# A recurrent mixer and a routed attention layer: a new order of steps, with weight lows, bank owners and logits redone

### What does this kernel compute?

```python
u = x @ Wi.T + bi;  g = sigmoid(x @ Wg.T + bg)
h_t = g_t * h_(t-1) + (1 - g_t) * u_t                   # scan over 1024 tokens
x = layernorm(x + h @ Wo.T + bo)
logits = normalized(x) @ normalized(sim) - sigmoid(gates)      # 8 experts
m = (logits > 0); where none is active: the top two experts
q, k, v = (einsum('tc,ecd,te->td', x, w, m) for w in (q_proj, k_proj, v_proj))   # D = 128
attn = softmax(causal(q @ k.T / sqrt(128))) @ v
final = einsum('td,edc,te->tc', attn, o_proj, m * softmax(masked relu(logits)))
out = layernorm(x + final)
```

### Which lines change?

Four things. All steps in `STEPS` are put in another order, with the same steps. The lows of all half weights are made on VectorE, in one instruction that also scales, and ScalarE no longer scales the raw weights in place. The first q, k, v product of each unit stands in the table of bank owners, in place of hand-written waits. And the four parts of a router logit (high and low of tokens and of the matrix) are accumulated in PSUM by six passes of 8 columns for a token tile, where four passes of 16 and 8 columns left two sums that VectorE added.

```diff
-POOL_LOWS = (1, 2, 3, 4, 5)
...
@@ bank_use
+    elif name == "qkv" and args[1] == 0 and CHUNKS[args[0]][1] == 0:
+        bank, signal = args[2], "vt_ready" if args[2] == 2 else "qk_split"
...
@@ low_made
-            at = 3 * part + n
-            if at in POOL_LOWS:
-                return "w_lows_by_gpsimd", POOL_LOWS.index(at) + 1
-            return "w_lows_by_vector", sum(d not in POOL_LOWS for d in range(at + 1))
+            return "w_lows", 3 * part + n + 1
...
@@ TensorE: logits
-                    dst = bank_of("logits", c)[:, j * 2 * E:(j + 1) * 2 * E]
                     at = slice(tok.start + j * P, tok.start + (j + 1) * P)
-                    for n, (s, k) in enumerate(((0, 0), (0, 1), (1, 0), (1, 1))):
-                        w = 2 * E if s == 0 else E
-                        r = pe.matmul(dst[:, 0:w], lhsT=x1t[:, u % X1T_RING, s * KC + k, at], rhs=sn[:, k, 0:w], start=n == 0, stop=n == 3)
+                    pairs = [p for k in range(KC) for p in split(
+                        lambda s: x1t[:, u % X1T_RING, s * KC + k, at], lambda s: sn[:, k, s * E:(s + 1) * E])]
+                    r = passes(bank_of("logits", c)[:, j * E:(j + 1) * E], pairs)
...
@@ TensorE: qkv
-                if c == 0 and e == 0:
-                    bank_read(pe, *(("gate", 2, 0), ("gate", 2, 1), ("spread", 3))[o])
                 wait(pe, "xm_ready", E * c + e + 1)
                 if e == 0 and tok.start == 0:
-                    if o < 2:
-                        wait(pe, "qk_split", 2 * (u - 1) + o + 1)
-                    else:
-                        wait(pe, "vt_ready", u)
+                    bank_ready(pe, ("qkv", c, e, o))
...
@@ ScalarE: w_high
-                r = act.activation(wqkv[:, 0, n, :, :, :].rearrange("p e k d -> p (e k d)")[:, half], raw[n][:, half], ACT.Copy, scale=UP)
-                if 3 * part + n in POOL_LOWS:
-                    r = act.activation(raw[n][:, half], raw[n][:, half], ACT.Copy, scale=UP)
-                r.then_inc(sem("qkv_high"), 1)
+                act.activation(wqkv[:, 0, n, :, :, :].rearrange("p e k d -> p (e k d)")[:, half], raw[n][:, half],
+                               ACT.Copy, scale=UP).then_inc(sem("qkv_high"), 1)
...
@@ VectorE: w_low
-                if 3 * part + n in POOL_LOWS:
-                    return
                 dve.wait_ge(sem("qkv_high"), 3 * part + n + 1)
                 high, low = (wqkv[:, s, n, :, :, :].rearrange("p e k d -> p (e k d)")[:, half] for s in range(2))
-                dve.scalar_tensor_tensor(low, raw[n][:, half], UP, high, ALU.mult, ALU.subtract).then_inc(sem(low_made(n, part)[0]), 1)
+                dve.scalar_tensor_tensor(low, raw[n][:, half], UP, high, ALU.mult, ALU.subtract).then_inc(sem("w_lows"), 1)
...
@@ VectorE: route_mask
-                dve.reduce_sum(scaled, bank_of("logits", c)[:, 0:n * 2 * E].rearrange("p (t s e) -> p t e s", t=n, s=2),
-                               AX.X).then_inc(free_signal("logits", c), 1)
+                wait(dve, "norm_step", 3 * c + 3)
+                dve.tensor_tensor(logit, bank_of("logits", c)[:, 0:n * E].rearrange("p (t e) -> p t e", t=n),
+                                  rnorm[:, 2, 0:n].unsqueeze(2).to_broadcast(per_tile), ALU.mult).then_inc(free_signal("logits", c), 1)
                 bank_read(dve, "logits", c)
-                wait(dve, "norm_step", 3 * c + 3)
-                dve.tensor_tensor(logit, scaled, rnorm[:, 2, 0:n].unsqueeze(2).to_broadcast(per_tile), ALU.mult).then_inc(sem("mask_step"), 1)
...
@@ GpSimd: w_low is gone
-            def w_low(n, part):
-                if n == 3 or 3 * part + n not in POOL_LOWS:
-                    return
-                half = slice(part * 1024, (part + 1) * 1024)
-                pool.wait_ge(sem("qkv_high"), 3 * part + n + 1)
-                high, low = (wqkv[:, s, n, :, :, :].rearrange("p e k d -> p (e k d)")[:, half] for s in range(2))
-                pool.tensor_tensor(low, raw[n][:, half], high, ALU.subtract).then_inc(sem(low_made(n, part)[0]), 1)
...
@@ STEPS, from the mask of chunk 0 to its first products
-x1_turn 0 0 | x_bias 1 | x1_turn 0 1 | inp 2 0 | h_split 1 1 | w_high 1 0 | logits 0 | gate 2 1 | route_mask 0 | w_low 1 0 |
-x1_sum 1 0 | tanh 2 1 | scan_in 2 0 | mask_turn 0 | x_bias 2 | x1_add 1 0 | spread 0 | spread 1 | spread 2 | spread 3 |
-inp 2 1 | mask 0 0 | mask 0 1 | w_high 2 0 | ln 1
-qkv 0 0 0 | mask 0 2
-qkv 0 1 0 | mask 0 3
-qkv 0 2 0 | mask 0 4 | w_high 0 1 | scan_in 2 1
+    x1_turn 0 1 | logits 0 | h_split 1 0 | h_split 1 1 | w_high 0 0 | w_high 1 0 | w_high 2 0 | x_bias 2 | tanh 2 0 |
+    route_mask 0 | w_low 0 0 | gate 2 0 | w_high 0 1 | x1_sum 1 0 | w_low 1 0 | mask_turn 0 | gate 2 1 | x1_add 1 0 |
+    spread 0 | spread 1 | mask 0 0 | mask 0 1 | mask 0 2 | ln 1 | spread 2 | spread 3 | inp 2 0 | inp 2 1
+qkv 0 0 0 | w_low 2 0
+qkv 0 0 2
+qkv 0 1 2 | w_low 0 1 | tanh 2 1 | scan_in 2 0
...
```

More of the change, by code:

```diff
@@ L62 @@
 STEPS = """
[L63 to L67, removed]
@@ L68 @@
-w_high 0 0 | gate 2 0 | scan_in 1 1 | ln 0 | w_low 0 0 | ln_apply 0 | scan 1 1 | norm_root 0 | h_split 1 0 | tanh 2 0 |
-x1_turn 0 0 | x_bias 1 | x1_turn 0 1 | inp 2 0 | h_split 1 1 | w_high 1 0 | logits 0 | gate 2 1 | route_mask 0 | w_low 1 0 |
-x1_sum 1 0 | tanh 2 1 | scan_in 2 0 | mask_turn 0 | x_bias 2 | x1_add 1 0 | spread 0 | spread 1 | spread 2 | spread 3 |
-inp 2 1 | mask 0 0 | mask 0 1 | w_high 2 0 | ln 1
-# under the products of q, k and v of chunk 0
-qkv 0 0 0 | mask 0 2
-qkv 0 1 0 | mask 0 3
@@ L75 @@
-qkv 0 2 0 | mask 0 4 | w_high 0 1 | scan_in 2 1
[L76 to L80, removed]
+w_prep 1 | x_split 0 0 | x_split 0 1 | w_prep 0 | biases | tanh 0 0 | gate 0 0 | gate 0 1 | scan_in 0 0 | sim_square |
+    inp 0 0 | scan 0 0 | x_split 1 0 | x_split 1 1 | sim_sum | tanh 0 1 | scan_in 0 1 | inp 0 1 | gate 1 0 | h_split 0 0 |
+    gate 1 1 | inp 1 0 | inp 1 1 | sim_norm 0 | scan 0 1 | tanh 1 0 | w_prep 2 | x_bias 0 | x_bias 1 | h_split 0 1 |
+    x1_sum 0 0 | x_split 2 0 | scan_in 1 0 | x1_add 0 0 | sim_norm 1 | ln 0 | sim_norm 2 | sim_norm 3 | gates_tanh |
+    tanh 1 1 | scan_in 1 1 | sim_norm 4 | ln_apply 0 | scan 1 0 | scan 1 1 | norm_root 0 | x1_turn 0 0 | x_split 2 1 |
+    x1_turn 0 1 | logits 0 | h_split 1 0 | h_split 1 1 | w_high 0 0 | w_high 1 0 | w_high 2 0 | x_bias 2 | tanh 2 0 |
+    route_mask 0 | w_low 0 0 | gate 2 0 | w_high 0 1 | x1_sum 1 0 | w_low 1 0 | mask_turn 0 | gate 2 1 | x1_add 1 0 |
+    spread 0 | spread 1 | mask 0 0 | mask 0 1 | mask 0 2 | ln 1 | spread 2 | spread 3 | inp 2 0 | inp 2 1
@@ L81 @@
+qkv 0 0 0 | w_low 2 0
 qkv 0 0 2
-qkv 0 1 2 | route_mask 1 | w_high 2 1
-qkv 0 2 2 | w_low 1 1 | x_load 3
+qkv 0 1 2 | w_low 0 1 | tanh 2 1 | scan_in 2 0
+qkv 0 0 1
+qkv 0 1 1 | mask 0 3
+qkv 0 2 2
 qkv 0 3 2
[L85 to L99, removed]
+qkv 0 1 0 | scan_in 2 1 | w_high 1 1 | mask 0 4
+qkv 0 2 1
+qkv 0 3 1 | w_low 1 1
+qkv 0 4 1 | scan 2 0 | scan 2 1 | ln_apply 1 | h_split 2 0 | h_split 2 1 | x_load 3 | norm_root 1
+qkv 0 2 0 | w_high 2 1
+qkv 0 3 0 | x1_turn 1 0
@@ L100 @@
+qkv 0 4 0 | x1_turn 1 1 | x1_sum 2 0 | logits 1 | mask 0 5 | mask 0 6
+qkv 0 5 0
+qkv 0 6 0 | w_low 2 1 | route_mask 1 | x_split 3 0
+qkv 0 5 1
+qkv 0 6 1
+qkv 0 4 2
+qkv 0 5 2 | mask_turn 1 | x_split 3 1
+qkv 0 6 2 | x1_sum 2 1 | gate 3 0 | inp 3 0 | x1_add 2 0 | mask 0 7
+qkv 0 7 0
+qkv 0 7 2 | x1_add 2 1 | mask_load 1 0 | mask 1 0 | mask 1 1 | tanh 3 0 | mask_load 1 1 | mask_load 1 2 | ln 2
+qkv 1 0 0
+qkv 1 1 0
+qkv 0 7 1
 qkv 1 0 1
-qkv 1 0 2 | x1_turn 2 1
-qkv 1 1 0
-qkv 1 1 1 | route_soft 0
+qkv 1 1 1 | route_max 0 | mask 1 2 | mask 1 3 | scan_in 3 0 | ln_apply 2
@@ L104 @@
+qkv 1 0 2
+qkv 1 2 1 | scan 3 0
+qkv 1 2 0
 qkv 1 1 2
[L105 to L109, removed]
+qkv 1 2 2
+qkv 1 3 1 | mask 1 4 | x1_turn 2 0 | x1_turn 2 1
 qkv 1 3 2
-qkv 1 4 0
+qkv 1 3 0 | norm_root 2
+qkv 1 4 0 | mask 1 5 | logits 2
 qkv 1 4 1
[L113 to L116, removed]
@@ L117 @@
-qkv 1 6 0 | h_split 3 1
-qkv 1 6 1
-qkv 1 6 2
[L120 to L136, removed]
-qkv 2 4 1
-qkv 2 4 2 | weigh 0 | mask_turn 3 | mask_load 3 0 | mask_load 3 1 | mask_load 3 2 | mask_load 3 3 | mask 2 6 | o_proj 0 0 0 |
-    o_proj 0 0 1 | gate 4 0 | o_proj 0 0 2 | tanh 4 0 | o_proj 0 0 3
-qkv 2 5 0 | mask 2 7 | inp 4 0 | mask 3 0
@@ L141 @@
[L141 to L160, removed]
@@ L161 @@
-qkv 3 3 2 | route_mask 4
-qkv 3 4 0
[L163 to L194, removed]
@@ L195 @@
-qkv 4 4 2 | p_turn 1 4 1 | tile_end 1 2 | score 1 6 | p_turn 1 5 0 | fin 0 4 4
-qkv 4 5 2
[L197 to L202, removed]
+qkv 1 5 1 | mask_load 1 3 | mask 1 6
@@ new lines @@
+qkv 1 6 1 | mask 1 7
+qkv 1 4 2 | gate 3 1 | route_soft 0 | route_mask 2 | route_max 1 | tanh 3 1 | inp 3 1 | mask_turn 2 | scan_in 3 1 |
+    mask_load 2 0
+qkv 1 5 2 | scan 3 1 | h_split 3 0
+qkv 1 5 0
+qkv 1 6 0
+qkv 1 7 0
+qkv 1 7 1
+qkv 1 6 2
+qkv 1 7 2 | h_split 3 1 | qkv_out 0 0 | qkv_out 0 1 | qkv_out 0 2 | x1_sum 3 0 | w_high 3 0 | mask 2 0 | score 0 0 |
```

(106 more changed lines are left out.)

14 lines of the change are left out of this document (8 added, 6 removed).

### What does the profiler show before the change?

How to read it: one execution, slowest core, us unless ns; L and a number is a source line. 1 busy time by engine, 2 the same in 40 slices (tenths; PEclk the granted TensorE clock), 3 DMA queues, 4 the chain that set the end, 5 groups by cost and what they waited for, 6 DMA issues and landing times.

```text
span 293.0 us, 4505 instructions; the slowest of 8 cores (286.5 to 293.0 us)
## 1 busy us (share of the span) xinstructions
PE 265.1 (90%) x1562; PEld 180.6 (62%) x1562; DVE 223.1 (76%) x487; ACT 110.4 (38%) x227; POOL 90.9 (31%) x115
## 2 busy tenths in 40 slices
PE   6693868779999999999999999999999999998990
...
DVE  3288999987995989867978759477896447767785
...
POOL 4366727503400070022410130002331233331475
PEclk9579768959999999999999999999999999999996
...
GB/s 113 199 204 287 293 37 0 75 20 55 0 1 34 184 1 2 0 105 42 1 2 0 0 2 0 48 99 0 1 0 2 0 0 2 20 51 75 73 20 54
DMA packets 12886, 15.41 MB, mean 53 GB/s; under 512 B 1472, under 2 KB 9024, under 8 KB 12864
## 3 DMA queue, kind: packets, MB, share of 16 engines
...
## 4 chain that ended last, share of the span: by engine, by line
PE 72%; DVE 17%; issue 2%; POOL 1%; ACT 0%; POOLq 0%; DVEq 0%
PE banks L537 66%; DVE x L1000 3%; PE banks L673 3%; DVE xm L1118 2%; DVE x L1180 1%; PE banks L589 1%; DVE hbuf L960 1%; DVE rt L1047 1%; DVE vbuf L1051 1%; DVE vbuf L1052 1%; PE banks L621 1%; DVE rt L1045 1%; DVE negmax L1138 1%; DVE st L982 1%; PE banks L605 1%
## 5 line engine op out<-in xcount | busy, mean ns | idle before, releaser
L537 PE MATMUL banks<-xm,wqkv 128*128 128x512 f16 (+1 forms) x720 | 138.0, 343 | 0.3 <-DVE xm L1118 0.3
L537 PEld LDWEIGHTS banks<-xm,wqkv 128*128 128x128 f16 x720 | 69.2, 100 | 52.2 <-issue 6.8
L1288 POOL TENSOR_TENSOR side<-side,tmp 128x256 f32<-128x256 f32 x48 | 38.0, 792 | 124.0 <-ACT tmp L867 121.2
L537 PE MATMUL banks<-wo_e,a 128*128 128x512 f32 x192 | 55.1, 421 | 0.0
L537 PEld LDWEIGHTS banks<-wo_e,a 128*128 128x128 f32 x192 | 35.4, 189 | 9.1
L1118 DVE TENSOR_TENSOR xm<-x1t,mk 128x2048 f16<-128x2048 f16 (+1 forms) x40 | 39.6, 1018 | 0.1
L1180 DVE SCALAR_TENSOR_TENSOR x<-banks,cw,x 128x256 f32<-128x256 f32 x64 | 30.8, 482 | 11.2 <-PE banks L537 8.4
L537 PE MATMUL banks<-xh,wr 128*128 128x512 f32 (+1 forms) x80 | 26.8, 426 | 3.8 <-DVE xl L933 2.4
L867 ACT ACTIVATE tmp<-banks,cw 128x256 f32<-128x256 f32 x48 | 20.6, 471 | 13.0 <-issue 12.6
L835 ACT ACTIVATE pt<-banks 128x512 f16<-128x512 f32 (+3 forms) x24 | 11.8, 490 | 33.7 <-PE banks L673 33.7
L1145 DVE TENSOR_TENSOR pt<-banks,pt 128x512 f16<-128x512 f32 (+3 forms) x24 | 13.3, 554 | 10.9 <-ACT pt L835 10.4
...
## 6 DMA issues: line engine op xcount, KB each, us to landing
...
```

What stands on the lines that cost most here:

```text
L537: r = pe.matmul(dst, lhsT=w, rhs=m, start=first and n == 0, stop=last and n == len(pairs) - 1)
L1288: pool.tensor_tensor(side[:, j % 2, :], side[:, j % 2, :], tmp[:, n % TMP_RING, :], ALU.add).then_inc(sem("side_added"), 1)
```

### What were the times without the change?

| what | before |
|---|---|
| time, median of 3 (lowest to highest) | 294.72 us (294.18 to 296.13) |
| time of that execution beside its span | the median of the runs, 294.72 us, beside a span of 293.0 us on the slowest core |
| spans of the eight cores | 286.5 to 293.0 us |
| TensorE busy | 265.1 us (90%) |
| VectorE busy | 223.1 us (76%) |
| ScalarE busy | 110.4 us (38%) |
| GpSimd busy | 90.9 us (31%) |
| TensorE busy in 0-10, 10-20, 20-30, 30-40 us | 10.00, 8.29, 4.87, 6.08 us |
| TensorE busy in 40-50, 50-60, 60-80 us | 9.14, 7.06, 18.75 us |
| granted TensorE clock in those seven stretches | 0.92, 0.57, 0.95, 0.84, 0.70, 0.98, 0.84 |
| TensorE busy in 80-260 us | 179.6 us, clock 1.00 |
| TensorE busy in 260-270, 270-280, 280-293 us | 8.86, 10.00, 6.09 us |
| first and last q/k/v product | 44.2 and 265 us |

### Faster or slower?

Faster: a run takes 3.4% less time than it did.

The changed kernel takes 284.54 us (median of 4 runs, 284.36 to 285.24); the kernel before takes 294.68 us beside it. The ratio is 0.966, with a 95% interval of 0.963 to 0.970: 10.1 us, or 3.4%, faster.

A forecast was written before the change was run, and what follows sets the result against it. The prediction took TensorE's own work to bound the kernel from about 65 to 265 us, and mainly waits for VectorE ahead of that. Its sum was 294.7 - 3 - 1 + 3 - 4, about 290 us; it predicted 290.3, range 286.0 to 296.5.

The forecast's parts named there:

- The reading that VectorE is held up while GpSimd works on large tiles: Between 28 and 59 us, VectorE instructions stretched while GpSimd works on large tiles add up to about 12 us.
- Nine us won by that, six lost to the lows on VectorE, so net 3 us: In the head, 9 of 12 us of stretching won; five lows at 1.19 us cost VectorE 6.0 us; net 3 us.
- The new order gives 4 us out of 15.8 us of idle time in the first 80 us: Reordered steps win 4 us of TensorE's 15.8 us head idle time, its lowered clock counted in.
- No idle time of TensorE behind the head: From about 65 to 265 us TensorE has no idle time at full clock, so only its own work counts.
- Two more passes for each of 16 token tiles cost 3.1 us: Router logits: extra passes, each with a 98 ns weight load, cost 3.1 us, 2.4 of them where TensorE is saturated.
- The strongest way to the other side: Head: lows cost 6 us on VectorE's chain, order wins nothing; about 298.5 us; slower by over 1% given 0.16.
- The clock: TensorE's lowered clock in the head, counted with its idle time in the 4 us given to the new order.

### Why the change gained 10 us, and where the forecast of 4 failed

The forecast was 290.3 us with a range of 286.0 to 296.5. The direction was right; the time, 284.5 us, is below the range.

The main cause is the weight lows of q, k and v, the low parts that are split off these weights. In the kernel before they cost about 9.5 us: with the old order kept and their making left out (logits and bank owners as changed), the kernel took 285.1 us beside 294.6 us for the kernel before. The change makes them for next to nothing, and it takes two of its parts together to do so. Off GpSimd alone, in the old order, they still cost 6.9 us (292.0 against 285.1 us), which is close to the time of six of them on VectorE (6 x 1.2 = 7.2 us). In the new order with five of them on GpSimd the kernel took 292.5 us. In the new order on VectorE it took 284.5 us, and leaving them out there gained nothing (287.2 us).

Point by point:

- **The reading that VectorE is held up while GpSimd works on large tiles.** Right. In the kernel before, a tensor_tensor of 16 elements started at 34.65 us and ended at 36.94, within 0.02 us of the end of GpSimd's bias addition; on the one core where GpSimd was idle at that moment it took 0.18 us. Two normalizations of 4.26 us ended 0.14 us after two lows of GpSimd. After the change they take 0.17 and 0.70 us.
- **Nine us won by that, six lost to the lows on VectorE, so net 3 us.** Right for the old order: with the lows on VectorE and the old order, the kernel was 0.8% faster, 2.5 to 3 us. Wrong for the changed kernel, and this is the step that failed: the 6 us were counted as lost without asking whether TensorE would wait for them. A low's 1.2 us counts only where VectorE's chain is what TensorE waits for. In the old order it is: the mask of chunk 1 came 21.2 us after that of chunk 0 with the lows on GpSimd, 17.3 us with them on VectorE, 13.9 us without them (medians of the cores). In the new order the second mask comes later still, 23.6 us after the first, but TensorE has the gate and input products of chunk 2, the output sums of chunk 1 and many products of chunk 0 to do in that time, and it is busy 9.6 to 10.0 us of every 10 between 40 and 60 us on all cores. On the slowest core VectorE made two lows, 2.35 us, right after chunk 0's mask, and then still waited 0.56 us for TensorE; without the lows that wait was 2.94 us. The 6 us should not have been taken off the gain.
- **The new order gives 4 us out of 15.8 us of idle time in the first 80 us.** Priced as a term of its own, which it isn't. The order was worth 2 to 3 us with the lows on GpSimd, 7.5 us with them on VectorE, and nothing without lows: 287.2 against 285.1 us in the old order, with runs that overlap (285.9 to 287.7 and 284.4 to 286.7 us). Its worth here lies in hiding the lows. Both parts of it do that: with the new order up to the first product alone the kernel took 287.9 us. The idle time itself was misread: it was 19.45 us (80 - 60.55), as TensorE was busy for 6.35 of the first 10 us and not for all of them.
- **No idle time of TensorE behind the head.** Right for the kernel before, and left out of account for the new one. There TensorE waits up to 3.1 us between 80 and 90 us, because VectorE waits up to 3.97 us for a DMA that brings masks. Half of the cores have this wait of 1.8 to 3.1 us, and they are the slow half: 281.8 to 282.8 against 276.4 to 277.9 us. With the old order and no lows no core waits longer than 1.0 us there. So on the slowest core, which is what is measured, the new order gives a part of its gain back.
- **Two more passes for each of 16 token tiles cost 3.1 us.** Too large. TensorE's busy time for the logits rose from 2.3 us (64 passes) to 3.2 us (96 passes), by 0.9 us. The price was that of a weight load, 98 ns, but the loads overlap one another and the passes: 96 loads of 96 ns kept the load path busy for 3.0 us in all.
- **The strongest way to the other side: the lows land on VectorE's chain, 298.5 us.** They did land there in the old order, and the kernel still took only 292.0 us. (The terms of that case add up to 298.7 us, and those of the forecast to 289.7.)
- **The clock.** The head's lower clock was counted in with the order. TensorE's idle time between 0 and 100 us fell from 19.3 to 12.8 us, and what the clock cost in busy time, by estimate, from 8.0 to 4.4 us (means of eight cores, from windows of 2 us). Idle products put into two of TensorE's waits in the kernel before raised the mean clock of the cores from 0.83 to about 0.9 in 30 to 50 us and brought only 0.3%, about 0.9 us. So a higher clock without a shorter chain on VectorE was worth little; how much of the 10 us the clock carries beside the shorter waits isn't shown.

With the 6 us left out, the passes at 0.9 us and no term for the order, the forecast's own sum is 294.7 - 9 - 1 + 0.9 = 285.6 us, 1.1 us from the measured time. That is worked out afterwards, and it has no term for the wait between 80 and 90 us, so some of the closeness is luck.

What stays open: why the new order without lows is 2.7 us slower than with them (287.2 against 284.5 us). The median core took nearly the same time in both (280.5 and 279.3 us), the slowest did not; the slowest core of each has the wait for the masks, and the lower clock behind it lasted longer without the lows (0.77 and 0.55 in the two stretches of 5 us from 85 us, against 0.68 and 0.98). The logits and the bank owners were not undone by themselves, so the 9.5 us hold what they are worth. No run moves the DMA of the masks, so what its wait costs is read from the cores alone.
